# Cross-attention and low-rank FFN: scores and FFN products split into three fp32r products, maxima over block-diagonal keys

## The diff under test

Nearly the whole body is reordered. The parts that matter:

- The queries are kept as a rounded fp32r part `qh` (ScalarE) and a remainder `ql` (VectorE); the keys as `kh`, `kl`, and `kbd`, which holds `kh` block-diagonally (128 x 308). The max pass is one 128-row fp32r product for each group and token tile, in a bank of its own, over `qh` and `kbd` alone.
- The scores are three fp32r products (hi·hi, lo·hi, hi·lo) and the `select` product, two groups of heads at a time in `quad`.
- V1 and U2 are split on the chip into fp32r parts (ScalarE rounds, GpSimd subtracts), and so are the FFN's `mid` (VectorE) and `h`: in the first half ScalarE rounds it, in the second VectorE, which also subtracts. Each FFN product becomes three fp32r products of 256 columns.
- x1 is transposed as it is; the rstd is spread over the partitions by a matmul and multiplied into P (128 x 256).
- The maxima of the second half are made before the values' products of the first.

```diff
 def max_pass(half, g):
-        for j in range(J):
-            rows_j = slice(HD * j, HD * (j + 1))
-            mm = pe.matmul(quad[:, j, N * k:N * (k + 1)], q[rows_j, g, P * t:P * (t + 1)], kf[rows_j, g, :],
-                           start=True, stop=True)
-    mm.then_inc(max_full, 1)
+        pe.matmul(max_bank[half][s % 4][:, 0:J * N], qh[:, g, tile_cols(t)], kbd[:, g, :],
+                  start=True, stop=True).then_inc(max_full, 1)
...
-def scores(half, g):
-        pe.matmul(quad[0:N, j, 0:TH], kf[rows_j, g, :], q[rows_j, g, half_cols(half)], start=True, stop=False)
+def scores(half, pair):
+    for i in range(2):
...
+        for j in range(J):
+            pe.matmul(quad[0:N, j, at], kbd[r, g, N * j:N * (j + 1)], qh[r, g, tokens], start=True, stop=False)
+        for j in range(J):
+            pe.matmul(quad[0:N, j, at], kl[r, g, :], qh[r, g, tokens], start=False, stop=False)
+        for j in range(J):
+            pe.matmul(quad[0:N, j, at], kbd[r, g, N * j:N * (j + 1)], ql[r, g, tokens], start=False, stop=False)
+        for j in range(J):
+            mm = pe.matmul(quad[0:N, j, at], select[r, g, :], mneg_t[r, tokens], start=False, stop=True)
...
-            mm = pe.matmul(back_bank[half][b][:, at:at + P], x1[:, t, P * c:P * (c + 1)], dg[:, t, :],
-                           start=True, stop=True)
+            mm = pe.transpose(back_bank[half][k][:, P * c:P * (c + 1)], x1[:, t, P * c:P * (c + 1)], ident[:])
...
+def spread_rstd(half):
+        mm = pe.matmul(rsb_bank[half][:, P * k:P * (k + 1)], rs2[:, t:t + 1].to_broadcast([P, P]), ident[:],
+                       start=True, stop=True)
...
-def hidden(half, f):
-    pe.matmul(h_bank[n % RING][:, 0:TH], v1[:, P * f:P * (f + 1)], mid[:, half_cols(half)],
-              start=True, stop=True).then_inc(h_full, 1)
+def hidden(half, pair):
+    for i in range(2):
+        pe.matmul(o, v1s[:, 0, cols], mid[:, 0, half_cols(half)], start=True, stop=False)
+        pe.matmul(o, v1s[:, 1, cols], mid[:, 0, half_cols(half)], start=False, stop=False)
+        mm = pe.matmul(o, v1s[:, 0, cols], mid[:, 1, half_cols(half)], start=False, stop=True)
...
-def down2(half, f):
-    pe.matmul(u2_bank[half][:, 0:TH], u2[:, f, :], h[:, f, :], start=(f == 0),
+def down2(half, pair):
+    for i in range(2):
+        for part in range(2):
+            pe.matmul(o, u2s[:, part, f, :], hs[:, n % HOLD, 0, TH * i:TH * (i + 1)],
+                      start=(f == 0 and part == 0), stop=False)
+    pe.wait_ge(h_lo, n + 1)
+    for i in range(2):
+        mm = pe.matmul(o, u2s[:, 0, f, :], hs[:, n % HOLD, 1, TH * i:TH * (i + 1)],
+                       start=False, stop=(f == FC - 1))
...
+def query_lo(half, g):        # VectorE
+    dve.scalar_tensor_tensor(out=ql[:, g, half_cols(half)], in0=q_bank[half][g][:, 0:TH],
+                             scalar=col["bq"][:, g:g + 1], in1=qh[:, g, half_cols(half)], op0=ALU.add,
+                             op1=ALU.subtract).then_inc(q_lo, 1)
...
+def middle(half):             # VectorE
+    dve.tensor_tensor(mid_f[:, cols], rsb_bank[half][:, 0:TH], p_sb[:, cols], ALU.mult).then_inc(mid_f_done, 1)
+    dve.tensor_copy(mid[:, 0, cols], mid_f[:, cols]).then_inc(mid_hi, 1)
+    dve.tensor_tensor(mid[:, 1, cols], mid_f[:, cols], mid[:, 0, cols], ALU.subtract).then_inc(mid_done, 1)
+def split(half, pair):        # VectorE; the copy only in the second half
+        dve.tensor_copy(hs[:, n % HOLD, 0, :], h[:, n % 2, :]).then_inc(h_hi_dve, 1)
+    dve.tensor_tensor(hs[:, n % HOLD, 1, :], h[:, n % 2, :], hs[:, n % HOLD, 0, :],
+                      ALU.subtract).then_inc(h_lo, 1)
...
+def round_h(pair):            # ScalarE, first half
+    act.activation(hs[:, pair % HOLD, 0, :], h[:, pair % 2, :], ACT.Copy).then_inc(h_hi_act, 1)
```

The new order of TensorE from the first half's scores on (cut):

```diff
+scores(0, 0); project_q(1, 0); project_q(1, 1); max_pass(1, 0); scores(0, 1)
+project_q(1, 2); max_pass(1, 1); project_q(1, 3); max_pass(1, 2); max_pass(1, 3)
+for g in range(G): weights_values(0, g)
+turn_max(1); scores(1, 0); turn_y(0); scores(1, 1); turn_back(0); turn_back(1); down1(0)
+weights_values(1, 0); spread_rstd(0); weights_values(1, 1); weights_values(1, 2); weights_values(1, 3)
+hidden(0, 0..2); turn_y(1)
```

More of the change, by code:

```diff
@@ L189, in turn, with keys, values @@
                         mm.then_inc(xt_full, 1)
[L191 to L205, removed]
+            def keys(c):
+                pe.wait_ge(wk_in[c], DMA)
+                pe.wait_ge(ct_done, c + 1)
+                for g in range(G):
+                    mm = pe.matmul(key_bank[:, N * g:N * (g + 1)], wk[:, c, P * g:P * (g + 1)], c_t[:, c, :],
+                                   start=(c == 0 and g == 0), stop=(c == LC - 1 and g == G - 1))
+                if c == LC - 1:
+                    mm.then_inc(k_full, 1)
+            def values(c):
+                if c == 0:
+                    pe.wait_ge(wv_in, DMA)
+                    pe.wait_ge(q_lo, G - 1)
+                mm = pe.matmul(val_bank[0:N, :], c_t[:, c, :], wv[:, c, :], start=(c == 0), stop=(c == LC - 1))
+                if c == LC - 1:
+                    mm.then_inc(v_full, 1)
             def mean_u1():
@@ L244, in max_pass @@
-                mm.then_inc(max_full, 1)
[L246 to L250, removed]
-            def scores(half, g):
[L253 to L259, removed]
-                for j in range(J):
-                    rows_j = slice(HD * j, HD * (j + 1))
-                    pe.matmul(quad[0:N, j, 0:TH], kf[rows_j, g, :], q[rows_j, g, half_cols(half)], start=True, stop=False)
[L263 to L266, removed]
+                    pe.wait_ge(kbd_dve, 2)
@@ new lines, in max_pass @@
+                    pe.wait_ge(kbd_act, 2)
+                if half == 1 and g == 0:
+                    pe.wait_ge(u1_done, 1)
+                for k in range(2):
+                    t, s = 2 * half + k, 2 * g + k
+                    deep = 4 if half == 0 else 2
+                    if s >= deep:
+                        pe.wait_ge(max_done, 2 * G * half + s + 1 - deep)
+                    pe.matmul(max_bank[half][s % 4][:, 0:J * N], qh[:, g, tile_cols(t)], kbd[:, g, :],
+                              start=True, stop=True).then_inc(max_full, 1)
@@ L267, in scores @@
                 mm.then_inc(sc_full, 1)
             def weights_values(half, g):
[L270 to L280, removed]
+                pe.wait_ge(exp_done, G * half + (g + 1 if half == 0 else G))
@@ L323, in down1, with turn_back @@
[L323 to L326, removed]
+            def turn_back(t):
+                half, k = divmod(t, 2)
+                pe.wait_ge(x1_done, t + 1)
+                for c in range(DC):
+                    mm = pe.transpose(back_bank[half][k][:, P * c:P * (c + 1)], x1[:, t, P * c:P * (c + 1)], ident[:])
+                mm.then_inc(back_full, 1)
@@ L327, in down1 @@
+            def down1(half):
+                pe.wait_ge(x1t_done, 2 * half + 2)
+                if half == 0:
+                    pe.wait_ge(u1_done, 1)
+                for c in range(DC):
                     mm = pe.matmul(p_bank[half][:, 0:TH], u1[:, c, :], x1t[:, c, half_cols(half)],
-                                   start=(i == 0), stop=(i == DC - 1))
+                                   start=(c == 0), stop=(c == DC - 1))
                 mm.then_inc(p_full, 1)
-            def hidden(half, f):
-                n = FC * half + f
-                if f == 0:
-                    pe.wait_ge(mid_done, half + 1)
+            def spread_rstd(half):
+                pe.wait_ge(ln2_rstd, half + 1)
+                for k in range(2):
+                    t = 2 * half + k
+                    mm = pe.matmul(rsb_bank[half][:, P * k:P * (k + 1)], rs2[:, t:t + 1].to_broadcast([P, P]), ident[:],
+                                   start=True, stop=True)
+                mm.then_inc(rsb_full, 1)
@@ L366, in _ @@
             mm.then_inc(ct_full, 1)
-            warm_up(6)
+            warm_up(2)
             turn(0)
+            keys(0)
             turn(1)
-            keys()
+            keys(1)
+            keys(2)
             project_q(0, 0)
@@ L404, in _ @@
+            turn_back(1)
+            down1(0)
             weights_values(1, 0)
-            scores(1, 2)
+            spread_rstd(0)
             weights_values(1, 1)
-            scores(1, 3)
-            turn_back(0)
             weights_values(1, 2)
-            down1(0)
             weights_values(1, 3)
+            for pair in range(RING):
+                hidden(0, pair)
             turn_y(1)
-            for f in range(RING):
-                hidden(0, f)
-            for f in range(FC):
-                down2(0, f)
-                if f == 7:
-                    turn_back(1)
-                if f == 10:
-                    down1(1)
-                if f + RING < FC:
-                    hidden(0, f + RING)
-                else:
-                    hidden(1, f + RING - FC)
@@ L425, in _ @@
-            for f in range(FC):
-                down2(1, f)
```

(120 more changed lines are left out.)

436 lines of the change are left out of this document (247 added, 189 removed).

## The computation

```python
# x (2, 2048, 512), ctx (2, 77, 384); H = 16 heads of hd = 32; rank 128, F = 2048
x = x + xattn(_layernorm(x), ctx, ...)
x = x + ffn(_layernorm(x), ...)

def xattn(x, xf):
    xn = layer_norm(x, norm_g, norm_b); xfn = layer_norm(xf, tnorm_g, tnorm_b)
    q = (xn @ Wq + bq); k = (xfn @ Wk + bk); v = (xfn @ Wv + bv)     # split in 16 heads
    w = softmax(einsum('bthd,bnhd->bhtn', q, k) / sqrt(hd))
    return einsum('bhtn,bnhd->bthd', w, v)

def ffn(x):
    P = x @ U1; H = gelu(P @ V1 + b1); Q = H @ U2
    return Q @ V2 + b2
```

## Where the time went without the edit

| what | value |
|---|---|
| time, median of 3 runs | 122.26 us (122.17 to 122.5) |
| the profiled execution | 122.79 us, span of the slowest core 121.0 us |
| spans of the cores | 111.8 to 121.0 us |
| busy: PE / PEld / DVE / ACT / POOL | 104.4 / 76.6 / 39.6 / 37.7 / 11.2 us |
| granted TensorE clock, mean of the slowest core | 0.854 |
| PEclk in 40 slices (tenths of full speed) | 9999999955999999955555555599998999999999 |
| chain that ended last | PE 79%, DVE 8%, issue 4%, ACT 4%, DMA 2% |

### One profiled run, no edit

One profiled execution on the slowest core, in us unless ns is written; L12 is line 12 of the kernel. 1 busy time (PEld: TensorE's weight loads), 2 busy tenths in 40 slices (PEclk: granted clock), 3 DMA queues, 4 the chain that ended last, 5 costly groups with the idle time before them and its releaser, 6 DMA issues.

```text
span 121.0 us, 2010 instructions; the slowest of 8 cores (111.8 to 121.0 us)
## 1 busy us (share of the span) xinstructions
PE 104.4 (86%) x705; PEld 76.6 (63%) x705; DVE 39.6 (33%) x86; ACT 37.7 (31%) x67; POOL 11.2 (9%) x26
## 2 busy tenths in 40 slices
PE   3979999399999969557599599979999999999970
PEld 3969977274477745346333395657898888688720
DVE  0744124654310023532965002159632101310032
ACT  4053111312165411100333650015616255255400
POOL 5240000110000000000054000000730000000000
PEclk9999999955999999955555555599998999999999
DMA  2899989910000000000000000000000000040004
GB/s 54 200 300 324 320 268 405 351 49 0 0 5 0 0 0 0 5 0 0 0 0 8 0 0 0 0 0 5 0 0 0 0 0 0 5 173 0 0 0 173
DMA packets 3352, 8.01 MB, mean 66 GB/s; under 512 B 502, under 2 KB 579, under 8 KB 3088
## 3 DMA queue, kind: packets, MB, share of 16 engines
q1 hardware_dynamic: 3344, 7.90, 20.0%
HBM read 6.85 MB, written 1.05 MB: 65 GB/s over the span
## 4 chain that ended last, share of the span: by engine, by line
PE 79%; DVE 8%; issue 4%; ACT 4%; DMA 2%; POOL 0%; DVEq 0%; ACTq 0%; POOLq 0%
PE quad L340 12%; PE bank L225 11%; PE quad L348 6%; PE bank L348 6%; PE quad L262 6%; PE quad L242 5%; PE bank L284 4%; PE bank L290 4%; PE bank L204 3%; PE quad L319 3%; PE quad L327 3%; DVE mneg L545 2%; PE bank L358 2%; PE bank L196 2%; PE bank L305 2%
## 5 line engine op out<-in xcount | busy, mean ns | idle before, releaser
L461 ACT ACTIVATE h<-quad,vec 128x256 f32<-128x256 f32 x32 | 15.0, 474 | 16.5 <-PE quad L340 16.5
L340 PE MATMUL quad<-mid,v 128*128 128x256 f32 x64 | 18.9, 383 | 0.0
L225 PE MATMUL bank<-xt,wq 128*128 128x256 f32 x64 | 15.6, 389 | 0.0
L454 ACT ACTIVATE w<-quad 77x1024 f32<-77x1024 f32 x8 | 8.2, 1020 | 20.7 <-PE quad L265 20.7
L340 PEld LDWEIGHTS quad<-mid,v 128*128 128x128 f32 x64 | 12.1, 192 | 2.0 <-issue 0.5
L225 PEld LDWEIGHTS bank<-xt,wq 128*128 128x128 f32 x64 | 11.6, 190 | 2.5 <-issue 1.1
L545 DVE TENSOR_REDUCE mneg<-quad 128x4 f32<-128x308 f32 x16 | 6.9, 475 | 11.9 <-PE quad L242 11.9
L348 PE MATMUL quad<-h,u 128*128 128x256 f32 x32 | 9.7, 386 | 0.0
L348 PE MATMUL bank<-h,u 128*128 128x256 f32 x32 | 9.3, 381 | 0.0
L262 PE MATMUL quad<-q,kf 32*77 32x256 f32 x64 | 7.3, 535 | 1.9 <-ACT w L454 1.3
L242 PEld LDWEIGHTS quad<-kf,q 32*128 32x128 f32 x128 | 5.2, 217 | 4.2 <-issue 4.2
(11 more groups left out here) (94 smaller groups left out, 118.8 us busy)
## 6 DMA issues: line engine op xcount, KB each, us to landing
xs<-in_x SPq DMA_DIRECT2D x4, 256.0 KB, 5.9
wq<-in_Wq SPq DMA_DIRECT2D x4, 256.0 KB, 6.9
v<-in_V SPq DMA_DIRECT2D x1, 1024.0 KB, 13.1
u<-in_U SPq DMA_DIRECT2D x1, 1024.0 KB, 15.1
out<-xs SPq DMA_DIRECT2D x4, 256.0 KB, 2.1
wk<-in_Wk SPq DMA_DIRECT2D x3, 256.0 KB, 5.4
wv<-in_Wv SPq DMA_DIRECT2D x1, 768.0 KB, 9.6
u<-in_U SPq DMA_DIRECT2D x1, 256.0 KB, 9.9
```

What stands on the lines that cost most here:

```text
L225: mm = pe.matmul(o[:, 0:TH], wq[:, g, P * c:P * (c + 1)], xt[:, c, half_cols(half)], start=(i == 0), stop=(i == DC - 1))
L340: pe.matmul(h_bank[n % RING][:, 0:TH], v1[:, P * f:P * (f + 1)], mid[:, half_cols(half)], start=True, stop=True).then_inc(h_full, 1)
L454: act.activation(w[:, half, J * g:J * (g + 1), :], quad[0:N, :, 0:TH], ACT.Exp).then_inc(exp_done, 1)
L461: act.activation(h[:, f, :], h_bank[n % RING][:, 0:TH], ACT.Gelu_apprx_tanh, bias=col["b1"][:, f:f + 1]).then_inc(gelu_done, 1)
```

## A guess before measuring

The prediction took TensorE, busy 104.4 of 121.0 us, to bound the kernel. 122.3 less 7 (attention), 1 (first half) and 5 (FFN) gave 109; 1 us for new hand-overs made 110 us, range 103 to 119.

## On the chip

Change in run time: -11.4%.

The changed kernel takes 109.23 us (median of 4 runs, 108.0 to 111.46) against 122.31 us (4 runs, 122.17 to 122.5) on the same chip; the ratio is 0.8856, with a 95% interval of 0.8805 to 0.8907: 13.1 us faster by these medians.

What follows compares the result with a forecast made beforehand.

Steps and rivals of the forecast that it cites:

- Attention, forecast 6 to 8 us: Second half's scores and max passes: one hand-over instead of two and max passes moved forward, net gain 6 to 8 us.
- the last two max passes, exposed from about 49 to 53 us, move forward under other work: Second half's attention: these passes get hidden under other work; part of the 6 to 8 us, no size of its own.
- Its reason for the half clock from about 50 us on: TensorE, about 50 to 78 us: half clock and waits because one score group follows the last one's exponential in the same tile.
- First half, forecast 1 us: First half's max pass, part of 6.4 us of TensorE time: perhaps 1 us gained, as block-diagonal keys cost VectorE steps.
- FFN, forecast 5 us: FFN, 34 us from 81 us on: three fp32r products replace each fp32 one and x1's turning fits gaps; 5 us gained.
- if a fp32r product costs a quarter: FFN products of 256 columns: three fp32r take 0.32 us against about 0.43 us in fp32, 10.3 us a half against 13.8.
- the slower case, half the price and 129 us: FFN: fp32r at half the fp32 cost, three take 0.64 us, FFN grows some 13 us, about 129 us; slower 0.15.
- the bound by other engines: FFN: ScalarE bounds the first half at 12.5 to near 14 us, VectorE the second at near 12 us.
- turning x1 fits into TensorE's gaps: FFN: transposing x1 was to fit into gaps in TensorE's work; counted within the 5 us, no size of its own.
- The clock: TensorE: a clock kept at half by the new gaps would also end slower, at about 129 us; slower 0.15.

## Looking back

### Why the number came out right and its terms did not

The forecast was 110 us, range 103 to 119, and faster; measured were 109.2 us. That the sum is so near is luck in part: a term that was too small (attention) and two that were too large (FFN and first half) met.

**The main cause.** The kernel is faster mainly because in its new order the attention waits less at hand-overs between engines, which shortens it directly and keeps TensorE's clock up, and only then because fp32r products are cheaper. With every product back in fp32 and only the new order kept (with its pairs of score groups and the raw turning of x1) the kernel took 113.9 us, 8.4 of the 13.1 us; the fp32r products gave the other 4.7 us. In that order-only kernel, taking the scores and exponentials one group at a time again cost 5.4 us (119.3 us), and turning the sums and results ahead of the second half's maxima again cost 2 to 4 us (117.5 us); if the two add up, they make the 8.4 us. The raw turning of x1 was not undone alone; with TensorE's waits filled, the way from the last exponential to the first V1 product is 8.0 us in the kernel before and 7.5 us in the changed one, which leaves little for it there.

**Attention, forecast 6 to 8 us, got 12.0 us** (first exponential to first V1 product, 47.8 to 35.8 us). The mechanism was right: half as many hand-overs between scores and exponentials. In the order-only kernel four exponentials spanned 5.45 us, one at a time 9.32 us. What the forecast gave no amount of its own is the clock: with idle matmuls in the waits of both kernels this way took 39.4 and 31.0 us, 8.4 us apart, near the upper end of the forecast; the other 3.6 us came by the clock. The step that failed is "the last two max passes, exposed from about 49 to 53 us, move forward under other work": with the second half's maxima back in their old place the kernel took 109.8 against 109.2 us. What the runs show to be worth time at that spot is letting the transposition of the maxima go ahead of that of the sums and results (the 2 to 4 us above, measured in fp32 with the maxima in their old place), which the forecast did not name. Its reason for the half clock from about 50 us on, that one group of scores follows the exponential of the last one, fits only the later part: the clock fell at 51.2 us on core 7, and the first of these scores starts at 57.2 us. The waits around the fall are between max passes and VectorE (1.14 us) and for VectorE's copy of the sums (1.46 us).

**First half, forecast 1 us, got nothing** up to the first exponential: the first q product came 3.0 us later (12.8 to 15.8 us) and the way from there to the exponential was 2.9 us shorter. The 3 us are mostly the clock: from 10 to 16 us it was granted at 0.50 on cores 0, 1 and 3, where the kernel before had 1.00, and with ten more idle matmuls in the prologue's waits the first q product came at 13.1 us. The change had cut four of the fifteen idle matmuls that stood there, an edit to which the forecast gave no term; that it is this cut which let the clock fall was not tested by itself. With filled waits the first exponential comes at 33.0 us in the kernel before and at 29.5 us in the changed one, so the work there was worth about 3.5 us, not 1.

**FFN, forecast 5 us, got 0.9 us** in its stretch (33.5 to 32.6 us) and 2.8 us in the time (112.0 us with its products in fp32). The price of the product was about right: an fp32r product of 256 columns starts 0.120 us after the last where an fp32 one took 0.432 us, so "if a fp32r product costs a quarter" became 28%, and the slower case, half the price and 129 us, did not come. (The forecast read 0.44 us at half clock for that case; in the row it named, the distance is 0.54 us, 59.88 to 60.42.) The Trainium skill gives, on its page TensorE: Matmul & The Clock Gate, section Back-to-back issue gap, N / 2.4 + 2.5 ns for a lone matmul at full clock, an estimate of 109 ns for 256 columns; the 120 ns of this trace are 10% above it, and the measurement decides.

The step that failed is the bound by other engines and "turning x1 fits into TensorE's gaps", with engines counted one by one. By the forecast's own counts the two halves went from 27.6 us to 14 and 12 us, 1.6 us less; the rest of its 5 us needed gaps in TensorE's work. Where nothing waited TensorE itself set the pace, 1.44 us a pair of blocks, and turning x1 took 0.35 us more each time. The products did give 4.6 us (1.44 against 1.73 us a pair), and turning x1 as it is about 1.1 us (1.8 us before, twice 0.35 us now), but most of it was given back. In the first half VectorE puts the subtraction of h (0.69 us) in one line with a division (0.68), a residual sum (0.69) or the statistics of the other half, and TensorE waits for the subtraction: pairs came 2.0 us and more apart, and without the first half's subtractions the stretch fell from 32.6 to 30.9 us. The timeline of the changed kernel (core 7) shows three more items, each about 1 us: the second half's first V1 product waits for P to be rounded and split on VectorE, the last pairs wait for the rounding and subtraction of h, and the turning of the second half's results now stands inside this stretch. These three are read from one trace; no run took them away.

**The clock** was named as a risk. Over the whole kernel it was neither risk nor gain, but only because two parts cancel. Idle matmuls in TensorE's waits took the kernel before from 122.1 to 115.2 us and the changed one from 109.2 to 102.8 us, and between the two filled ones 12.4 us remain. Of what the clock costs, the change took away 3.6 us in the attention and added nearly 3 us in the prologue. I had held the clock for a good part of the gain after reading the two traces, since the core of the kernel before that kept full clock longest was the fastest (111.8 us at 0.95 against 121.0 at 0.854); for the whole time this pair of runs refutes it. Within each step of the order the clock does take part; how much of the 5.4 us of the pairs is wait and how much is clock was not taken apart. Nor do the parts add up: the fp32r FFN was worth 2.8 us in the changed kernel (112.0 against 109.2 us), but only 0.7 us once the attention was in fp32 (113.9 against 113.3 us).

### What to carry to other kernels

Where two engines hand one tile back and forth, count the hand-overs before the products: two groups of scores per hand-over gave 5.4 us here, all products at about a quarter of the price 4.7 us. When an engine is freed of work by giving more to another, list the second engine's whole order in that stretch, the other half's work included, not its total. And see what a wait does to TensorE's clock: if the granted clock is at half behind a row of short waits, idle matmuls in them are a cheap test, and here a gain that neither version had taken. Compare stage by stage with them, too: the equal totals here (7 and 6.5 us) hid a gain of 3.6 us in one stage and a loss of nearly 3 us in another.

### What the runs showed of the hardware

- Idle matmuls in waits paid about 7 us (30 of them) in the kernel before and 6.5 us (26) in the changed one. In the kernel before TensorE was busy for 5.47 of the 10 us from 50 us on (core 7), no wait of it there was over 1.5 us, and the granted clock was 0.56 of full in that stretch and 0.50 in the next, that is at 1.2 GHz. The Trainium skill (TensorE: Matmul & The Clock Gate, section HAM oscillation — how this bites in real kernels) describes a clock that falls behind waits for DMA and advises a loop order without such waits between the products. The waits described there are longer; in this trace the clock fell behind shorter ones, for VectorE and ScalarE, and the measurement decides. The advice to wait less bears out: with the waits filled the granted clock was 1.00 in the same stretches.
- Four fp32r products with 32 rows each on four row groups take 0.12 us together for 256 columns at full clock, as long as one product with 128 rows (0.120 us), and 0.21 us at half clock.
- The same program differs from core to core with the clock: core 1 of the kernel before had 111.8 us at 0.950, core 7 121.0 us at 0.854. The first exponential to the first V1 product took 40.7 us on the one and 48.5 us on the other, the FFN's products 33.5 and 33.9 us.
